# An LSTM with a residual on one core: GpSimd's adds wait for the turned low part of h, and a block's preparation is spread anew over its steps

## The chip, the cores and the metric

The kernel runs on one core of a Trainium2 chip. The metric is the device time of one execution in microseconds. A core has TensorE (PE, matrix products), VectorE (DVE), ScalarE (ACT, functions), GpSimd (POOL) and SyncE (SP, which here only issues DMAs); each runs its own queue of instructions in order, and they meet at semaphores.

## The reference

`x` has 32 sequences of 512 steps of 512 numbers. One LSTM layer runs over it, with `h0` = `cond_1024`, and its output is added to `x`:

```python
xW = jnp.einsum('ntd,dg->ntg', x, Wx) + b
def step(carry, xw_t):
    prev_h, prev_c = carry
    a = xw_t + prev_h @ Wh
    i = jax.nn.sigmoid(a[:, :Hd]);        f = jax.nn.sigmoid(a[:, Hd:2 * Hd])
    o = jax.nn.sigmoid(a[:, 2*Hd:3*Hd]);  g = jnp.tanh(a[:, 3 * Hd:])
    next_c = f * prev_c + i * g
    next_h = o * jnp.tanh(next_c)
    return ((next_h, next_c), next_h)
out = x + hs            # hs: the h of all 512 steps
```

Everything is float32; there are 512 steps that depend on each other.

## The kernel before, in words

The 128 partitions hold 4 slices of 128 hidden units (index j) times 32 sequences. A step's four gates lie in one PSUM bank, `Z[s]`; four steps make a block (TB = 4, s = 0 to 3), and there are 128 blocks. `run_blocks` writes out blocks 0, 1 and the last four and loops over the others two at a time.

Float32 products are made from float16 parts. x, Wx, Wh and h are scaled by powers of two and each is cut in a high and a low part; a product is high x high, high x low and low x high. For every step TensorE does 48 products of the x part (`input_part`, which needs only x and runs ahead) and 48 of the h part (`recurrent_part`: 32 with the high part of h, `hT_hi`, in two halves, then 16 with the low part, `hT_lo`).

A step goes round one ring. TensorE finishes `Z`; ScalarE makes sigmoids and tanh in two halves (`act`, lines 353 and 355); VectorE (`step`, lines 472 to 497) makes `fc`, `ig` and `c` of both halves, ScalarE `tanh_c`, VectorE `h_hi` and its 32 x 32 turn `hT_hi`, half by half, on which the next step's products start; then `h` in float32 (L492), its low part `h_lo` (L494) and the turn `hT_lo` (L497). Line 491 lets `h` of step t be written only when the y add of step t - 2 is through, since the buffer `h32` has two halves. GpSimd adds `x_res` to `h32` (L547, the y add), and SP stores y once a block.

Beside this each block of x is prepared ahead. For block m: `max_of_x` (L387) reduces x to `xmax` on VectorE; `share_xmax` (L518) makes the maximum over the partitions on GpSimd; `scale_block` (L392 to L401) makes the four powers of two from it in four small instructions of VectorE; `turn_x` (L379) turns x into `x_T`; ScalarE cuts `x_hi` (L323, after step s = 1) and GpSimd `x_scaled` (L524) and `x_lo` (L528). During block n, the order after each step is:

- VectorE: s = 0, scales of block n+1; s = 1, turn of n+1; s = 2, maximum of n+2.
- GpSimd: each step's y add; after s = 1, `cut_x_lo` of n+1; after s = 2, `share_xmax` of n+2.

An all-reduce and an ordinary add are different code on GpSimd; the program has an instruction without operands (ISA) ahead of the first of each kind.

Of the kernel before, what the change touches and what calls it, by code (L numbers as in the profile page):

```python
# [15 lines left out]
def lstm_residual(nc, x, h0, Wx, Wh, bias, out):  # L16
# [20 lines left out]
    with ctx:  # L37
# [6 lines left out]
        def sem(name):  # L44
            return ctx.enter_context(nc.semaphore(name))
# [98 lines left out]
        h32_done = sem("h32_done")  # L144
        h_lo_done = sem("h_lo_done")
        hT_lo_done = sem("hT_lo_done")
# [23 lines left out]
        def x_scale(r):  # L170
            return scales[:, r, 0:1].bitcast(F32)
# [10 lines left out]
        def started(value):  # L182
            return not isinstance(value, int) or value > 0
# [189 lines left out]
        def _(v):  # L373
            def turn_x(n, r, count):
                v.wait_ge(x_loaded[r], 16 * NJ * count)
                if started(n):
                    v.wait_ge(x_hi_cut, n)
                    v.wait_ge(x_lo_cut, n)
                nc.vector.transpose(x_T[:, :, :, :].rearrange("p ch t b -> p t ch b"),  # L379
                                    x_in[:, r].rearrange("p t (ch l) -> p t ch l", ch=NCH)).then_inc(x_turned, 1)  # L380

            def max_of_x(n, r, count):
                v.wait_ge(x_loaded[r], 16 * NJ * count)
                if started(n):

                    v.wait_ge(scales_done, n)
                nc.vector.tensor_reduce(xmax[:, :], x_in[:, r].rearrange("p t c -> p (t c)"), AX.X, ALU.max,  # L387
                                        apply_absolute_value=True).then_inc(xmax_done, 1)

            def scale_block(n, r):  # L390
                v.wait_ge(xmax_shared, n + 1)
                nc.vector.tensor_scalar(xfield[:, :], xmax_all[:, :].bitcast(I32), 255 << MANT, None,  # L392
                                        ALU.bitwise_and).then_inc(xfield_done, 1)
                v.wait_ge(xfield_done, n + 1)
                nc.vector.tensor_scalar(xfield_n[:, :], xfield[:, :], float(LOW_FIELD << MANT), -1.0,
                                        ALU.max, ALU.mult).then_inc(xfield_n_done, 1)
                v.wait_ge(xfield_n_done, n + 1)
                nc.vector.tensor_scalar(zs[:, :], xfield_n[:, :], zs_of_x[:, :], zs_of_h[:, :],
                                        ALU.add, ALU.min).then_inc(zs_done, 1)
                v.wait_ge(zs_done, n + 1)  # L400
                nc.vector.scalar_tensor_tensor(scales[:, r], scale_mul[:, :], zs[:, :], scale_add[:, :],  # L401
                                               ALU.mult, ALU.add).then_inc(scales_done, 1)

            def weight_scale(k):

                for ch in range(NCH):
                    v.wait_ge((wx_loaded, wh_loaded)[k][ch], 16 * NJ)
                    nc.vector.tensor_reduce(wmax4[:, k, ch:ch + 1], (wx_raw, wh_raw)[k][:, ch], AX.X, ALU.max,
                                            apply_absolute_value=True).then_inc(wmax4_done, 1)
                v.wait_ge(wmax4_done, NCH * (k + 1))  # L410
                nc.vector.tensor_reduce(wmax[:, k:k + 1], wmax4[:, k], AX.X, ALU.max).then_inc(wmax_done, 1)
                v.wait_ge(wmax_shared, k + 1)
                nc.vector.tensor_scalar(wfield[:, k:k + 1], wmax_all[:, k:k + 1].bitcast(I32), 255 << MANT, None,
                                        ALU.bitwise_and).then_inc(wfield_done, 1)
                v.wait_ge(wfield_done, k + 1)
                nc.vector.tensor_scalar(wfield_c[:, k:k + 1], wfield[:, k:k + 1], float(LOW_FIELD << MANT), None,
                                        ALU.max).then_inc(wfield_c_done, 1)
                v.wait_ge(wfield_c_done, k + 1)
                nc.vector.tensor_scalar(w_scale[:, k:k + 1], wfield_c[:, k:k + 1], -1.0,
                                        float((2 * EXP_ONE + TOP) << MANT), ALU.mult, ALU.add).then_inc(w_scale_done, 1)  # L420

            def cut_w_lo(k, ch):
                lo, hi, raw = (wx_lo, wh_lo)[k], (wx_hi, wh_hi)[k], (wx_raw, wh_raw)[k]
                v.wait_ge((wx_hi_cut, wh_hi_cut)[k], ch + 1)
                for j in range(NJ):
                    cut = nc.vector.scalar_tensor_tensor(as_tiles(lo[:, ch])[:, j], by_tile(raw[:, ch])[:, j],
                                                         w_scale[:, k:k + 1].bitcast(F32), as_tiles(hi[:, ch])[:, j],
                                                         ALU.mult, ALU.subtract)
                cut.then_inc((wx_lo_cut, wh_lo_cut)[k], 1)
# [16 lines left out]
            def prepare():  # L446
                nc.vector.memset(c[:, :], 0.0).then_inc(c_cleared, 1)
                max_of_x(0, 0, 1)
                turn_x(0, 0, 1)
                weight_scale(0)  # L450
                v.wait_ge(h0_loaded, 16 * NJ)
                nc.vector.transpose(h0_T[:, :, :], h0_in[:, :].rearrange("p (ch l) -> p ch l", ch=NCH)).then_inc(h0_turned, 1)
                for ch in range(NCH):
                    cut_w_lo(0, ch)
                weight_scale(1)
                scale_tables()
                scale_block(0, 0)
                max_of_x(1, 1, 1)
                for ch in range(NCH):
                    cut_w_lo(1, ch)  # L460

# [37 lines left out]
            def block(i, n, r, has):  # L499
                for s in range(TB):  # L500
                    step(n * TB + s, s, r)
                    if has(1) and s == 0:
                        scale_block(n + 1, 1 - r)
                    if has(1) and s == 1:
                        turn_x(n + 1, 1 - r, i + 1 + r)
                    if has(2) and s == 2:
                        max_of_x(n + 2, r, i + 2)

            prepare()
            v.wait_ge(c_cleared, 1)  # L510
# [2 lines left out]
        @block_ctx.gpsimd  # L513
        def _(pool):
            def share_xmax(n):
                pool.wait_ge(xmax_done, n + 1)
                pool.sem_inc(xmax_seen, 1)
                nc.gpsimd.partition_all_reduce(xmax_all[:, :], xmax[:, :], P, bass.bass_isa.ReduceOp.max).then_inc(xmax_shared, 1)  # L518

            def cut_x_lo(n, r):  # L520
                pool.wait_ge(x_turned, n + 1)
                pool.wait_ge(scales_done, n + 1)
                pool.sem_inc(scales_seen, 1)
                nc.gpsimd.tensor_scalar(x_scaled[:, :], x_T[:, :, :, :].rearrange("p ch t b -> p (ch t b)"),  # L524
                                        x_scale(r), None, ALU.mult).then_inc(x_scaled_done, 1)
                pool.wait_ge(x_scaled_done, n + 1)
                pool.wait_ge(x_hi_cut, n + 1)
                nc.gpsimd.tensor_tensor(x_lo[:, r], x_scaled[:, :].rearrange("p (ch tb) -> p ch tb", ch=NCH),  # L528
                                        x_hi[:, r], ALU.subtract).then_inc(x_lo_cut, 1)

            for k in range(2):
                pool.wait_ge(wmax_done, k + 1)
                nc.gpsimd.partition_all_reduce(wmax_all[:, k:k + 1], wmax[:, k:k + 1], P,
                                               bass.bass_isa.ReduceOp.max).then_inc(wmax_shared, 1)
            share_xmax(0)
            cut_x_lo(0, 0)
            share_xmax(1)

            def block(i, n, r, has):
                for s in range(TB):  # L540
                    t = n * TB + s
                    pool.wait_ge(h32_done, t + 1)
                    if s == 0:
                        pool.wait_ge(res_loaded[r], (i + 1) * (16 * NJ))
                        if started(i):
                            pool.wait_ge(y_stored[r], i * (16 * NJ))
                    nc.gpsimd.tensor_tensor(y[:, r, s], h32[:, s % 2], x_res[:, r, s], ALU.add).then_inc(y_done, 1)  # L547
                    if has(1) and s == 1:
                        cut_x_lo(n + 1, 1 - r)
                    if has(2) and s == 2:  # L550
                        share_xmax(n + 2)

            run_blocks(pool, block)


# [12 lines left out]
```

## Time and profile before

| | us |
|---|---|
| median of 3 timed runs (lowest, highest) | 2901.87 (2901.34, 2902.7) |
| profiled execution | 2904.1 |
| its span | 2902.2 |
| PE busy | 2738.0 (94%) |
| VectorE busy | 1967.8 (68%) |
| ScalarE busy | 1238.9 (43%) |
| GpSimd busy | 630.4 (22%) |
| chain that ended last | issue 39%, PE 25%, DVE 25%, ACT 6%, POOL 3% |

Busy is the union of an engine's instructions. Matrix products are pipelined, so a busy TensorE need not be at its peak; its granted clock is at the upper of its two levels in every slice but the first. "Issue" is time in which the profile shows nothing that an engine waits for. For GpSimd such idle time stands ahead of the all-reduce and of the y add behind it.

### The profile page before, as it was taken

How to read it: one execution, taken by the hardware profiler on the slowest of the kernel's cores; microseconds unless marked ns; L12 is line 12 of the kernel's file. 1: busy time of each engine (PE TensorE's matmuls, PEld its weight loads, DVE VectorE, ACT ScalarE, POOL GpSimd, SP SyncE). 2: the span in 40 equal slices, each digit the busy share in tenths (PEclk: the TensorE clock that was granted, in tenths of full speed). 3: DMA queues.
4: the chain of work that ended last, by engine and by line, in shares of the span. 5: the costliest groups of instructions: out<-in, count | busy, mean ns of one | idle time of the engine just before them, and what ended most of it. 6: DMA issues, size and time to landing. Idle time of an engine off the chain costs nothing.

```text
span 2902.2 us, 122776 instructions
## 1 busy us (share of the span) xinstructions
PE 2738.0 (94%) x49152; PEld 1276.7 (44%) x49152; DVE 1967.8 (68%) x7481; ACT 1238.9 (43%) x3722; POOL 630.4 (22%) x902
## 2 busy tenths in 40 slices
PE   3999999999999999999999999999999999999998
PEld 0444444444444444444444444444444444444444
DVE  6666666666666666666666666666666666666666
ACT  2444444444444444444444444444444444444444
POOL 0222222222222222222222222222222222222221
PEclk6999999999999999999999999999999999999999
DMA  6111111111111111111111111111111111111110
GB/s 135 35 40 33 33 40 36 33 33 41 35 33 36 40 33 33 43 33 33 37 39 33 33 39 37 33 33 41 35 33 36 40 33 33 41 35 33 36 41 24
DMA packets 223520, 109.94 MB, mean 38 GB/s; under 512 B 25216, under 2 KB 222464, under 8 KB 222464
## 3 DMA queue, kind: packets, MB, share of 16 engines
q1 hardware_dynamic: 223488, 109.48, 15.2%
q8 instruction: 24, 0.39, 0.1%
q14 instruction: 8, 0.07, 0.0%
HBM read 75.83 MB, written 33.55 MB: 38 GB/s over the span
## 4 chain that ended last, share of the span: by engine, by line
issue 39%; PE 25%; DVE 25%; ACT 6%; POOL 3%; POOLq 1%; DMA 0%; DVEq 0%; SPq 0%; ACTq 0%
PE Z L247 25%; DVE h_hi L464 7%; DVE h_lo L494 4%; DVE h L492 3%; DVE x_T L379 3%; ACT tanh_c L359 3%; ACT act L353 3%; POOL y L547 2%; DVE c L479 2%; DVE fc L475 2%; DVE ig L477 1%; DVE xmax L387 1%; DVE c L486 1%; DVE hT_hi L469 1%; POOL xmax_all L518 1%
## 5 line engine op out<-in xcount | busy, mean ns | idle before, releaser
L247 PE MATMUL Z<-wh_hi,hT_hi 128*32 128x512 f16 x8176 | 796.1, 380 | 55.0 <-DVE hT_hi L469 55.0
L353 ACT ACTIVATE act<-Z,scales 128x192 f32<-128x192 f32 x1022 | 427.1, 418 | 926.4 <-PE Z L247 926.4
L247 PE MATMUL Z<-wx_hi,x_hi 128*32 128x512 f16 x8176 | 795.6, 379 | 17.8 <-POOL x_lo L528 17.8
L247 PE MATMUL Z<-wx_lo,x_hi 128*32 128x512 f16 x8176 | 795.6, 379 | 0.0
L247 PE MATMUL Z<-wx_hi,x_lo 128*32 128x512 f16 x8176 | 795.4, 379 | 0.0
L247 PE MATMUL Z<-wh_lo,hT_hi 128*32 128x512 f16 x8176 | 794.6, 379 | 0.0
L247 PE MATMUL Z<-wh_hi,hT_lo 128*32 128x512 f16 x8176 | 532.2, 380 | 55.4 <-DVE hT_lo L497 51.1
L475 DVE TENSOR_TENSOR fc<-act,c 128x64 f32<-128x64 f32 x512 | 115.6, 226 | 672.3 <-ACT act L353 672.3
L547 POOL TENSOR_TENSOR y<-h,x_res 128x128 f32<-128x128 f32 x512 | 228.1, 452 | 1118.1 <-issue 894.5
L464 DVE SCALAR_TENSOR_TENSOR h_hi<-act,scales,tanh_c 128x64 f16<-128x64 f32 x1024 | 392.3, 383 | 113.0 <-ACT tanh_c L359 86.1
L359 ACT ACTIVATE tanh_c<-c 128x64 f32<-128x64 f32 x1024 | 262.4, 256 | 367.5 <-DVE c L486 345.7
L247 PEld LDWEIGHTS Z<-wh_hi,hT_hi 128*32 128x32 f16 x8176 | 217.0, 96 | 337.4 <-DVE hT_hi L469 143.5
L247 PEld LDWEIGHTS Z<-wh_hi,hT_lo 128*32 128x32 f16 x8176 | 194.6, 96 | 348.1 <-DVE hT_lo L497 181.2
L330 ACT ACTIVATE Z<-bias_bc,scales 128x512 f32<-128x512 f32 x511 | 344.4, 674 | 0.0
L247 PEld LDWEIGHTS Z<-wx_hi,x_hi 128*32 128x32 f16 x8176 | 218.6, 97 | 242.8 <-issue 20.5
L355 ACT ACTIVATE act<-Z,scales 128x64 f32<-128x64 f32 x1022 | 320.6, 314 | 0.0
L247 PEld LDWEIGHTS Z<-wx_hi,x_lo 128*32 128x32 f16 x8176 | 218.6, 97 | 223.2 <-issue 0.7
L247 PEld LDWEIGHTS Z<-wx_lo,x_hi 128*32 128x32 f16 x8176 | 218.5, 97 | 222.9 <-issue 0.7
L247 PEld LDWEIGHTS Z<-wh_lo,hT_hi 128*32 128x32 f16 x8176 | 218.1, 97 | 199.3
L494 DVE SCALAR_TENSOR_TENSOR h_lo<-h,scales,h_hi 128x128 f16<-128x128 f32 x512 | 256.1, 500 | 18.1
L469 DVE STREAM_TRANSPOSE hT_hi<-h_hi 128x64 f16<-128x64 f16 x1024 | 246.6, 241 | 17.8
L518 POOL PARTITION_ALL_REDUCE xmax_all<-xmax x128 | 48.4, 378 | 906.8 <-issue 906.8
(51 smaller groups left out, 1683.4 us busy)
## 6 DMA issues: line engine op xcount, KB each, us to landing
x_in<-in_x SPq DMA_DIRECT2D x512, 64.0 KB, 2.1
x_res<-in_x SPq DMA_DIRECT2D x512, 64.0 KB, 2.1
out_y<-y SPq DMA_DIRECT2D x512, 64.0 KB, 1.7
wx_raw<-in_Wx SPq DMA_DIRECT2D x16, 256.0 KB, 8.6
wh_raw<-in_Wh SPq DMA_DIRECT2D x16, 256.0 KB, 18.6
bias_bc<-in_bias SPq DMA_DIRECT2D x4, 64.0 KB, 2.0
h_in<-in_h SPq DMA_DIRECT2D x4, 16.0 KB, 13.4
```

Of the source, the lines that this page charges most:

```text
L247: return nc.tensor.matmul(bank[L * j:L * j + B, :], lhsT, rhs, start=False, stop=last, skip_group_check=True)
L330: nc.scalar.activation(Z[s][:, :], bias_bc[:, :], ACT.Copy, scale=scale).then_inc(bias_placed, 1)
L353: nc.scalar.activation(half_gates(act, a)[:, 0:3], half_gates(Z[s], a)[:, 0:3], ACT.Sigmoid, scale=scale).then_inc(sig_done, 1)
L355: nc.scalar.activation(half_gates(act, a)[:, 3], half_gates(Z[s], a)[:, 3], ACT.Tanh, scale=scale).then_inc(tanh_g_done, 1)
L359: nc.scalar.activation(half(tanh_c, a), half(c, a), ACT.Tanh).then_inc(tanh_c_done, 1)
L379: nc.vector.transpose(x_T[:, :, :, :].rearrange("p ch t b -> p t ch b"), x_in[:, r].rearrange("p t (ch l) -> p t ch l", ch=NCH)).then_inc( ...
L464: nc.vector.scalar_tensor_tensor(half(h_hi, a), half_gates(act, a)[:, 2], h_scale(q), half(tanh_c, a), ALU.mult, ALU.mult).then_inc(h_hi_d ...
L469: nc.vector.transpose(hT_hi[:, NCH // 2 * a:NCH // 2 * (a + 1), :], half(h_hi, a).rearrange("p (ch l) -> p ch l", l=L)).then_inc(hT_hi_don ...
L475: nc.vector.tensor_tensor(half(fc, 0), half_gates(act, 0)[:, 1], half(c, 0), ALU.mult)
L492: nc.vector.tensor_tensor(h32[:, s % 2], act[:, 2 * C:3 * C], tanh_c[:, :], ALU.mult).then_inc(h32_done, 1)
L494: nc.vector.scalar_tensor_tensor(h_lo[:, :], h32[:, s % 2], h_scale(q), h_hi[:, :], ALU.mult, ALU.subtract).then_inc(h_lo_done, 1)
L547: nc.gpsimd.tensor_tensor(y[:, r, s], h32[:, s % 2], x_res[:, r, s], ALU.add).then_inc(y_done, 1)
```

## The change

Three edits. The y add on GpSimd waits for `hT_lo_done`, where it waited for `h32_done`. In the steps of a block VectorE's order becomes: s = 0, turn of n+1; s = 1, nothing; s = 2, maximum of n+2; s = 3, scales of n+2. Ahead of the loops the scales of block 1 are made right after its maximum, and GpSimd's `share_xmax(1)` moves ahead of `cut_x_lo(0)`.

```diff
@@ prepare, on VectorE
                 scale_block(0, 0)
                 max_of_x(1, 1, 1)
+                scale_block(1, 1)
                 for ch in range(NCH):
                     cut_w_lo(1, ch)
@@ block, on VectorE
                     step(n * TB + s, s, r)
                     if has(1) and s == 0:
-                        scale_block(n + 1, 1 - r)
-                    if has(1) and s == 1:
                         turn_x(n + 1, 1 - r, i + 1 + r)
                     if has(2) and s == 2:
                         max_of_x(n + 2, r, i + 2)
+                    if has(2) and s == 3:
+
+                        scale_block(n + 2, r)
@@ GpSimd
             share_xmax(0)
+            share_xmax(1)
             cut_x_lo(0, 0)
-            share_xmax(1)
@@ block, on GpSimd
-                    pool.wait_ge(h32_done, t + 1)
+
+                    pool.wait_ge(hT_lo_done, t + 1)
```

VectorE before, the end of step s = 0 of block 1 and the first instruction of its step s = 1 (`xfield`, `xfield_n`, `zs` and `scales` are the four instructions of `scale_block`):

```order
L497 STREAM_TRANSPOSE hT_lo<-h_lo 128x128 [waits h_lo_done]
L392 TENSOR_SCALAR xfield<-xmax_all 128x1 [waits xmax_shared]
L395 TENSOR_SCALAR xfield_n<-xfield 128x1 [waits xfield_done]
L398 TENSOR_SCALAR zs<-xfield_n,zs_of_x,zs_of_h 128x1 [waits xfield_n_done]
L401 SCALAR_TENSOR_TENSOR scales<-scale_mul,zs,scale_add 128x4 [waits zs_done]
L475 TENSOR_TENSOR fc<-act,c 128x64 [waits sig_done]
```

VectorE after, the end of step s = 3 of block 0 and the first instruction of block 1:

```order
L498 STREAM_TRANSPOSE hT_lo<-h_lo 128x128 [waits h_lo_done]
L392 TENSOR_SCALAR xfield<-xmax_all 128x1 [waits xmax_shared]
L395 TENSOR_SCALAR xfield_n<-xfield 128x1 [waits xfield_done]
L398 TENSOR_SCALAR zs<-xfield_n,zs_of_x,zs_of_h 128x1 [waits xfield_n_done]
L401 SCALAR_TENSOR_TENSOR scales<-scale_mul,zs,scale_add 128x4 [waits zs_done]
L476 TENSOR_TENSOR fc<-act,c 128x64 [waits sig_done]
```

The four instructions of the scales are the same ones; the piece of before stands after step s = 0 of block 1 and makes the scales of block 2, the piece of after stands one step earlier, after s = 3 of block 0, and makes the same scales. The all-reduce that `xmax_shared` stands for follows the reduce of s = 2.

GpSimd, the body of the loop, from the y add of s = 1 to that of s = 3, of after (before has the same rows with `h32_done` in place of `hT_lo_done`):

```order
L550 TENSOR_TENSOR y<-h,x_res 128x128 [waits hT_lo_done]
L526 TENSOR_SCALAR x_scaled<-x_T,scales 128x512 [waits x_turned,scales_done]
L530 TENSOR_TENSOR x_lo<-x_scaled,x_hi 128x512 [waits x_hi_cut,x_scaled_done]
L545 REGISTER_ALU
L550 TENSOR_TENSOR y<-h,x_res 128x128 [waits hT_lo_done]
L518 REGISTER_ALU
L520 ISA [waits xmax_done]
L520 ISA xmax_all<-xmax 128x1
L545 REGISTER_ALU
L550 ISA
L550 TENSOR_TENSOR y<-h,x_res 128x128 [waits hT_lo_done]
```

Nothing moved on GpSimd inside a block; only what the y adds wait for changed, and `x_turned` comes a step earlier.

## Rows read from the trace of the kernel before

**Rows 1.** Waits: engine, line, waited for: us in total, times, longest.

```profile
POOL xmax_all L518 <- issue: 906.8, 127, 7.8
POOL y L547 <- issue: 894.5, 127, 7.8
DVE h L492 <- POOL y L547: 35.1, 84, 1.4
```

**Rows 2.** Timeline of VectorE, two starts of s = 0: start, us, engine, line, operation.

```profile
156.73 0.23 DVE L475 TENSOR_TENSOR fc<-act,c 128x64 f32<-128x64 f32 x1 [1.95 <-ACT act L353]
...
2724.63 0.23 DVE L475 TENSOR_TENSOR fc<-act,c 128x64 f32<-128x64 f32 x1 [1.96 <-ACT act L353]
```

**Rows 3.** Timeline of VectorE, steps s = 3, 0 and the start of 1.

```profile
1411.51 0.23 DVE L475 TENSOR_TENSOR fc<-act,c 128x64 f32<-128x64 f32 x1 [1.04 <-ACT act L353]
...
1411.97 0.22 DVE L479 TENSOR_TENSOR c<-fc,ig 128x64 f32<-128x64 f32 x1
...
1412.85 0.24 DVE L469 STREAM_TRANSPOSE hT_hi<-h_hi 128x64 f16<-128x64 f16 x1
...
1414.03 0.35 DVE L494 SCALAR_TENSOR_TENSOR h_lo<-h,scales,h_hi 128x128 f16<-128x128 f32 x1
1414.42 0.31 DVE L497 STREAM_TRANSPOSE hT_lo<-h_lo 128x128 f16<-128x128 f16 x1
...
1416.68 0.23 DVE L475 TENSOR_TENSOR fc<-act,c 128x64 f32<-128x64 f32 x1 [1.96 <-ACT act L353]
...
1421.87 0.22 DVE L475 TENSOR_TENSOR fc<-act,c 128x64 f32<-128x64 f32 x1 [1.17 <-ACT act L353]
```

**Rows 4.** Timeline of TensorE, high part after s = 2, then high and low after s = 3.

```profile
1408.02 0.40 PE L247 MATMUL Z<-wh_hi,hT_hi 128*32 128x512 f16 x4 [0.47 <-DVE hT_hi L469]
...
1413.42 0.39 PE L247 MATMUL Z<-wh_hi,hT_hi 128*32 128x512 f16 x4
...
1415.14 1.04 PE L247 MATMUL Z<-wh_hi,hT_lo 128*32 128x512 f16 x16
```

**Rows 5.** Timeline of VectorE, step s = 2 ahead of it.

```profile
1405.61 0.23 DVE L475 TENSOR_TENSOR fc<-act,c 128x64 f32<-128x64 f32 x1 [1.09 <-ACT act L353]
...
1406.62 1.05 DVE L464 SCALAR_TENSOR_TENSOR h_hi<-act,scales,tanh_c 128x64 f16<-128x64 f32 x1
...
1407.73 0.23 DVE L469 STREAM_TRANSPOSE hT_hi<-h_hi 128x64 f16<-128x64 f16 x1
...
1408.90 0.65 DVE L494 SCALAR_TENSOR_TENSOR h_lo<-h,scales,h_hi 128x128 f16<-128x128 f32 x1
1409.59 0.31 DVE L497 STREAM_TRANSPOSE hT_lo<-h_lo 128x128 f16<-128x128 f16 x1
1409.82 0.64 DVE L387 TENSOR_REDUCE xmax<-x_in 128x1 f32<-128x512 f32 x1
```

**Rows 6.** Timeline of GpSimd in the same block.

```profile
1404.76 1.58 POOL L524 TENSOR_SCALAR x_scaled<-x_T,scales 128x512 f32<-128x512 f32 x1 [1.40 <-DVE x_T L379]
1406.42 1.17 POOL L528 TENSOR_TENSOR x_lo<-x_scaled,x_hi 128x512 f16<-128x512 f32 x1
1408.95 0.46 POOL L547 TENSOR_TENSOR y<-h,x_res 128x128 f32<-128x128 f32 x1 [1.35 <-DVE h L492]
1416.56 0.38 POOL L518 PARTITION_ALL_REDUCE xmax_all<-xmax  x1 [7.16 <-issue]
```

**Rows 7.** Timeline of GpSimd, block 0.

```profile
72.14 0.38 POOL L518 PARTITION_ALL_REDUCE xmax_all<-xmax  x1 [5.87 <-issue]
80.08 0.86 POOL L547 TENSOR_TENSOR y<-h,x_res 128x128 f32<-128x128 f32 x2 [7.57 <-issue]
```

**Rows 8.** Timeline of VectorE, block 0.

```profile
72.55 0.15 DVE L392 TENSOR_SCALAR xfield<-xmax_all 128x1 int32<-128x1 int32 x1 [1.35 <-POOL xmax_all L518]
...
73.24 0.22 DVE L401 SCALAR_TENSOR_TENSOR scales<-scale_mul,zs,scale_add 128x4 int32<-128x4 int32 x1
...
80.54 0.49 DVE L486 TENSOR_TENSOR c<-fc,ig 128x64 f32<-128x64 f32 x1
```

## The prediction

> **What bounds the kernel now.** I read the list of waits first. VectorE's first instruction of a step waits for ScalarE, ScalarE for TensorE, so the work goes round one ring per step; off the ring GpSimd shows two large idle sums that no engine explains: 906.8 us ahead of the all-reduce and 894.5 us ahead of the y add behind it, 127 times each, 7.14 and 7.04 us a time. VectorE waits 35.1 us for y adds [rows 1]. Then the length of a block of four steps: two `fc` rows at the start of a step s = 0, 116 blocks apart, give (2724.63 - 156.73) / 116 = 22.14 us [rows 2].
>
> Then the timeline of one block. The steps s = 3 and s = 0 are quiet: `fc` at 1411.51, 1416.68 and 1421.87, 10.36 us for two, 5.18 each [rows 3]. In such a step `hT_hi` starts 1.34 us after `fc` and `hT_lo` 2.91; TensorE takes the high part of h at 1413.42, 1.91 after `fc`, and the low part 1.72 later, back to back with its x part. Where it has to wait, it starts 0.29 after the turn's start (1407.73 to 1408.02) [rows 3, 4, 5]. So TensorE is the bound of a quiet step, and VectorE's chain has 1.91 - 1.34 - 0.29 = 0.28 us to spare; for the low part some 0.3. From the high part's start to the next `fc` it is 1416.68 - 1413.42 = 3.26. Four quiet steps would be 20.72; the block loses 22.14 - 20.72 = 1.42. Of this, s = 2 loses 5.90 - 5.18 = 0.72: `h_hi` takes 1.05 us there while GpSimd's `x_lo` runs, and `h_lo` 0.65 beside the y add [rows 5, 6]. s = 1 loses the other 0.70: there `h` waits for the late y add of s = 3, behind the all-reduce.
>
> **What the change does in a block.** Call X the end of the `xmax` reduce of s = 2: 1409.82 + 0.64 = 1410.46 [rows 5]. The all-reduce starts at 1416.56 and ends at 1416.94, X + 6.48 (the 127 waits give the same: 7.14 less the 1.05 from the y add's end to X, plus 0.38). The next y add comes 7.04 later on average, at X + 13.52 [rows 1, 6]. Neither piece is touched: the all-reduce still waits for the same reduce and has a y add ahead of it and one behind [rows 6].
>
> *The scales at s = 3 (126 times).* In the old place, after `hT_lo` of s = 0, the maximum is long there. In the new one VectorE comes to `xfield` at about X + 4.3 (1.11 + 2.91 + 0.31, below) and the maximum comes at X + 6.48. All that VectorE does next, step s = 0 first of all, is queued behind it. `xfield` starts 0.03 after the all-reduce, `scales` 0.69 after `xfield`, and ends 0.22 later [rows 7, 8]; an instruction that waits for nothing starts about 0.08 before the end of the one ahead, so `fc` of s = 0 is at 6.48 + 0.03 + 0.69 + 0.15 = X + 7.35. Undisturbed it would be: the turn of s = 2, plus 0.29 + 3.26 to `fc` of s = 3, against 1.57 + 0.23 + 0.64 from the same turn to X; that is X + 1.11, and one quiet step more is X + 6.29. It is 1.06 late, 0.28 of it spare, and about 0.07 comes back because ScalarE's results are all there when the late step starts: stall **0.71** per block.
>
> *The old loss of s = 1 goes.* The next `fc` is at 7.35 + 1.56 + 3.26 = X + 12.17. The late y adds start at X + 13.52, 1.35 after it, the one that `h` needs ends at 1.80, and `h` is due at about 2.24. No wait. But the two adds now lie beside `c` and the second `h_hi`. At 80.08 such a pair made `c` take 0.49 (the other `c` of its step starts are 0.23) [rows 7, 8]. With the adds 1.0 to 1.2 after `fc` the first half slips a little past its spare time; later than that only the second `h_hi` slips, 0 to 0.25, inside its own. I take **0.03** of stall and 0.1 of slip for `hT_lo`; bounds 0 and 0.15.
>
> *s = 1 to s = 2.* The y add of s = 1 waits for `hT_lo`: 2.91 + 0.31 + 0.08 = 3.30 after `fc`, ends at 3.76. Behind it on GpSimd stands `x_scaled`, which no longer waits for `x_T` (turned a step earlier; `x_hi` too is ready in time), and takes 1.58; `x_lo` follows 0.08 later [rows 6]: at 5.42, with the slip 5.5. The `fc` of s = 2 is at 5.18, so `x_lo` starts 0.24 to 0.5 into the step, 0.33 taken, instead of 0.81. In the old place the blocked `h_hi` ended 1.25 after `x_lo`'s start (1406.42 to 1407.67). Now it is the first `c` (due 0.46 to 0.69 into the step) that is held, until 0.33 + 1.25 = 1.58: 0.89 late, less 0.28, stall 0.61. If `c` gets in first, the second `fc` is held instead, and the stall is about 0.5; with the whole slip and `c` held it is 0.77. `h_lo` loses its 0.30 of collision (0.65 against 0.35), so the low part adds nothing. I take **0.60**, bounds 0.50 and 0.77.
>
> At this place the Trainium skill says more than the rows. The rows show `x_scaled` from 1404.76 to 1406.34 beside the `fc` at 1405.61, which takes 0.23 as in a quiet step, so it holds up nothing, while `x_lo` holds `h_hi` [rows 3, 5, 6]. The page "SBUF — State Buffer", section "Who interferes with whom", says that a VectorE instruction with two inputs in SBUF contends with any GpSimd instruction that reads SBUF, and that the loser is blocked for the whole of it. By that rule `x_scaled` too would hold `fc` of s = 2, now that it ends at 5.34 and not clear of it; that is the third rival.
>
> *The rest.* The y add of s = 2 now runs beside the reduce (the reduce has one input; no row shows such an instruction slowed) and ends at about X; if the code for the all-reduce waited for it, that is 0 to 0.05. SP's orders: the load of x behind an earlier `x_T` still stands behind the store that waits for the late y add, so it goes out after it, for data needed some 20 us later; hidden. Head: one more set of scales ahead of the low cut of Wh (0.69 + 0.22, and the all-reduce's 0.38 before it), and GpSimd's first x work behind a second all-reduce; in return no wait for the maximum in step 0: +1 us, bounds 0 and 2. Tail: the last y add waits for `hT_lo` instead of running beside `h_lo`: 0.35 + 0.31 + about 0.05, +0.7 us.
>
> **The sum.** New block 20.72 + 0.71 + 0.03 + 0.60 = 22.06; before 22.14. 126 x -0.077 = -9.7 us, head and tail +1.7: -8 us. The profiled execution took 2904.1 us with a span of 2902.2; the median of the timed runs is 2901.87, and -8 from there (or from the execution, less its 2.2 over that median) gives **2894 us**. The stall moves far more than it shrinks: 0.70 at s = 1 becomes 0.71 at s = 0.
>
> **The rivals.**
> 1. *No wait at s = 3.* If the maximum came before VectorE asks, the 0.71 would be gone: 2894 - 126 x 0.71 = 2805. For it: 0.38 us of work only. Against: 127 waits of 7.14 us, and the all-reduce had all its inputs at X in each; nothing loads its code earlier than before. Chance 0.05.
> 2. *`c` gets in ahead of `x_lo`, or the y add starts the GpSimd chain sooner.* Then s = 2 loses 0.50 and no more: 22.14 - 0.18 a block, 2882. For it: at 0.46 against 0.33 to 0.5 it is close. Chance 0.14.
> 3. *GpSimd's x work costs more in its new place (the slower side).* Its chain now falls on the first two-input instructions of s = 2. Where the blocking starts before `ig` or `fc` has gone, the whole front slips, by 1.05 against the 0.89 above; with the adds of s = 3 and s = 0 costing 0.15 at s = 1, that is 22.06 + 0.17 + 0.12 = 22.35, +36 us, 2930; the first piece alone is 2915. It decides from 0.08 us of added stall a block on. For it: four of the seven instructions there have two inputs. Against: `x_scaled` beside `fc` at full speed. By the page's rule above it would be the first piece. Chance 0.22, centre 2915.
> 4. *The all-reduce comes later*, because the y add now ends at X, or because loading its code takes longer: each 0.1 us is a full 0.1 of stall at s = 0, since nothing is spare there, 12.6 us in all; 0.15 gives 2913. Against: in before the y add is through 1.05 us ahead of X and the code still comes only after X, so its start hangs on the reduce. Chance 0.11.
>
> **How the numbers follow.** A change of this kernel can be told from none by about 0.2%, 5.8 us: 2896.1 and 2907.7 are the edges. The forecast has 0.48; its terms' errors add up to some 10 us, so of it 0.24 is faster, 0.16 the same, 0.08 slower; its own range is 2882 to 2908. With rivals 1 and 2 (all faster but 0.02) and 3 and 4 (slower but 0.05): faster 0.41, same 0.23, slower 0.36. The sum of lowest bounds (0.66 + 0 + 0.50) is 2872, of the highest (0.78 + 0.15 + 0.77) 2940; I cut both ends: 2866 to 2924, which leaves rival 1 and the worst of rival 3 out.
>
> **What the new profile would show.** `xfield` in 126 waits for the all-reduce, 2.2 us each, and a step s = 0 of about 5.9 us; no wait of `h` for a y add, a step s = 1 near 5.2; y adds that start behind `hT_lo`; `h_lo` at 0.35 mean instead of 0.50; `c` or the second `fc` of s = 2 at about 1.1 us instead of `h_hi`; a step s = 2 of 5.7 to 5.9. The forecast is wrong if the maximum arrives by X + 4, if s = 1 still stalls, or if s = 2 goes over 6.0.

## The result, and the profile after

The changed kernel took 2938.27 us (median of 4, 2932.42 to 2941.39) against 2902.28 for before on the same chip: ratio 1.0119, interval 1.01 to 1.0138. It is 1.2% slower; 2894 was forecast, and the time lies outside the range of 2866 to 2924. The profiled execution took 2932.42 with a span of 2930.5, 28.3 over before's.

The list of waits of the changed kernel (engine, line, waited for: us, times, longest) answers to [rows 1]:

```profile
POOL y L550 <- issue: 884.9, 126, 7.7
POOL xmax_all L520 <- issue: 777.2, 126, 6.6
...
DVE xfield L392 <- POOL xmax_all L520: 277.4, 127, 2.7
...
DVE fc L476 <- issue: 18.6, 60, 0.3
```

The wait of `h` for a y add is gone, as forecast, and `xfield` waits 2.2 us a time (127 times, the one at the head among them), as forecast. The last row has no counterpart in before: 60 times, 0.31 us, VectorE waits for nothing that the profile shows. Its place is seen in the timeline of VectorE (start, us, engine, line, operation), at the end of two neighbouring blocks, and the two block starts 116 apart that answer to [rows 2]:

```profile
163.10 0.23 DVE L476 TENSOR_TENSOR fc<-act,c 128x64 f32<-128x64 f32 x1 [0.34 <-issue]
...
1389.81 0.22 DVE L401 SCALAR_TENSOR_TENSOR scales<-scale_mul,zs,scale_add 128x4 int32<-128x4 int32 x1
1389.95 0.22 DVE L476 TENSOR_TENSOR fc<-act,c 128x64 f32<-128x64 f32 x1
...
1411.60 0.15 DVE L392 TENSOR_SCALAR xfield<-xmax_all 128x1 int32<-128x1 int32 x1 [2.33 <-POOL xmax_all L520]
...
1412.29 0.22 DVE L401 SCALAR_TENSOR_TENSOR scales<-scale_mul,zs,scale_add 128x4 int32<-128x4 int32 x1
1412.82 0.23 DVE L476 TENSOR_TENSOR fc<-act,c 128x64 f32<-128x64 f32 x1 [0.31 <-issue]
...
2753.62 0.22 DVE L476 TENSOR_TENSOR fc<-act,c 128x64 f32<-128x64 f32 x1 [0.31 <-issue]
```

`fc` follows `scales` by 0.14 at one block and by 0.53 at the next. What lies in the longer gap are the records of line 192, the loop, between 1405 and 1440 (engine, operation, duration in ns, first and last start):

```profile
L192 DVEq COMPARE_BRANCH  x1: 56/56/56, 1412.4 to 1412.4; - x1
L192 DVEq FUSED_REGOPS  x1: 85/85/85, 1412.7 to 1412.7; - x1
```

The branch itself is short; 0.25 us without any record lie between it and the register operation that opens the next round. A block is (2753.62 - 163.10) / 116 = 22.33 us, 0.19 more than before. In s = 2 the timelines of VectorE and of GpSimd answer to [rows 5, 6]:

```profile
1400.31 0.23 DVE L476 TENSOR_TENSOR fc<-act,c 128x64 f32<-128x64 f32 x1 [1.69 <-ACT act L353]
...
1400.92 1.18 DVE L482 TENSOR_TENSOR fc<-act,c 128x64 f32<-128x64 f32 x1
...
1402.49 0.23 DVE L470 STREAM_TRANSPOSE hT_hi<-h_hi 128x64 f16<-128x64 f16 x1
...
1403.66 0.35 DVE L495 SCALAR_TENSOR_TENSOR h_lo<-h,scales,h_hi 128x128 f16<-128x128 f32 x1
...
1404.28 0.64 DVE L387 TENSOR_REDUCE xmax<-x_in 128x1 f32<-128x512 f32 x1
```

```profile
1398.70 0.46 POOL L550 TENSOR_TENSOR y<-h,x_res 128x128 f32<-128x128 f32 x1 [1.96 <-DVE hT_lo L498]
1399.14 1.58 POOL L526 TENSOR_SCALAR x_scaled<-x_T,scales 128x512 f32<-128x512 f32 x1
1400.80 1.22 POOL L530 TENSOR_TENSOR x_lo<-x_scaled,x_hi 128x512 f16<-128x512 f32 x1
1404.44 0.46 POOL L550 TENSOR_TENSOR y<-h,x_res 128x128 f32<-128x128 f32 x1 [2.42 <-DVE hT_lo L498]
1411.19 0.38 POOL L520 PARTITION_ALL_REDUCE xmax_all<-xmax  x1 [6.30 <-issue]
1418.39 0.87 POOL L550 TENSOR_TENSOR y<-h,x_res 128x128 f32<-128x128 f32 x2 [6.82 <-issue]
```

`x_lo` starts 0.49 into the step and now holds the second `fc` until its own end; `h_lo` is back at 0.35. So it is in 94 of the 116 blocks from block 6 on, with `x_lo` 0.50 into the step on average. In the other 22 `x_lo` comes at 0.32 and holds the `c` ahead of it:

```profile
908.74 1.22 DVE L480 TENSOR_TENSOR c<-fc,ig 128x64 f32<-128x64 f32 x1
```

The y add no longer meets `h_lo`.

From the VectorE timelines of all runs I took the mean distance from the first `fc` of a step to that of the next, over 116 blocks. The column s = 3 holds what VectorE does behind `hT_lo` of s = 3, so also the wait for the maximum:

| kernel | s = 0 | s = 1 | s = 2 | s = 3 | block | ratio to before (interval) |
|---|---|---|---|---|---|---|
| before | 5.18 | 5.88 | 5.89 | 5.18 | 22.14 | |
| forecast for the change | 4.82 | 5.21 | 5.78 | 6.24 | 22.06 | 0.997 |
| changed | 4.85 | 5.28 | 5.76 | 6.44 | 22.33 | 1.0119 (1.01 to 1.0138) |
| e1, wait only | 5.18 | 5.47 | 5.69 | 5.18 | 21.52 | 0.9709 (0.9694 to 0.9724) |
| e2, order only | 4.85 | 5.46 | 5.66 | 6.57 | 22.53 | 1.0157 (1.0141 to 1.0172) |
| e4, scales back | 5.18 | 5.36 | 5.78 | 5.18 | 21.50 | 0.9707 (0.969 to 0.9724) |
| e8, branch first | 4.84 | 5.25 | 5.77 | 6.27 | 22.14 | 1.0008 (0.9999 to 1.0017) |
| e5, x_lo on VectorE | 4.85 | 5.25 | 5.18 | 6.19 | 21.46 | 0.969 (0.9675 to 0.9705) |
| e6, four h32 | 5.18 | 5.24 | 5.92 | 5.18 | 21.52 | 0.9723 (0.9708 to 0.9738) |
| e7, all | 5.18 | 5.18 | 5.18 | 5.18 | 20.72 | 0.9369 (0.9354 to 0.9383) |

The kernel before ran at 2902 to 2914 us on the chips used, so ratios are compared, not times.

### The profile page after: what moved, and what is told of

Same layout as the page of the kernel before. It is cut to its first block, busy times and chain, and to the rows that moved or that the text cites. A ratio compares the mean times of both kernels' runs of the same rounds, so it can differ in the third digit from the quotient of the medians.

```text
span 2930.5 us, 122772 instructions
## 1 busy us (share of the span) xinstructions
PE 2725.3 (93%) x49152; PEld 1279.9 (44%) x49152; DVE 1904.7 (65%) x7481; ACT 1243.4 (42%) x3722; POOL 637.8 (22%) x902
## 4 chain that ended last, share of the span: by engine, by line
PE 34%; issue 31%; DVE 26%; ACT 5%; POOL 2%; POOLq 1%; DVEq 1%; DMA 1%; SPq 0%
PE Z L247 34%; DVE fc L482 4%; DVE h_hi L465 4%; DVE xmax L387 3%; ACT tanh_c L359 3%; DVE c L480 2%; ACT act L353 2%; DVE fc L476 2%; DVE ig L478 2%; POOL xmax_all L520 2%; DVE h_lo L495 2%; DVE c L487 2%; DVE zs L398 1%; DVE hT_hi L470 1%; DVE h L493 1%
## 5 line engine op out<-in xcount | busy, mean ns | idle before, releaser
L476 DVE TENSOR_TENSOR fc<-act,c 128x64 f32<-128x64 f32 x512 | 114.8, 224 | 529.4 <-ACT act L353 510.8
L465 DVE SCALAR_TENSOR_TENSOR h_hi<-act,scales,tanh_c 128x64 f16<-128x64 f32 x1024 | 308.9, 302 | 106.8 <-ACT tanh_c L359 86.2
L247 PEld LDWEIGHTS Z<-wh_hi,hT_lo 128*32 128x32 f16 x8176 | 216.0, 96 | 225.6 <-DVE hT_lo L498 81.2
L482 DVE TENSOR_TENSOR fc<-act,c 128x64 f32<-128x64 f32 x512 | 210.7, 412 | 0.0
```

The source lines that it names most:

```text
L247: return nc.tensor.matmul(bank[L * j:L * j + B, :], lhsT, rhs, start=False, stop=last, skip_group_check=True)
L465: nc.vector.scalar_tensor_tensor(half(h_hi, a), half_gates(act, a)[:, 2], h_scale(q), half(tanh_c, a), ALU.mult, ALU.mult).then_inc(h_hi_d ...
L476: nc.vector.tensor_tensor(half(fc, 0), half_gates(act, 0)[:, 1], half(c, 0), ALU.mult)
L482: nc.vector.tensor_tensor(half(fc, 1), half_gates(act, 1)[:, 1], half(c, 1), ALU.mult)
```

## The experiments

**The two halves of the change.** e1 is before with the new wait only; e2 is the changed kernel with the old wait.

e1, against before (in all diffs here, ... stands for lines left out):

```diff
-                    pool.wait_ge(h32_done, t + 1)
+                    pool.wait_ge(hT_lo_done, t + 1)
```

> Only the y add's wait is changed (hT_lo instead of h32); the order of the preparation is that of before. Theory A (the added wait by itself gains, the move of the scales loses): s = 1 falls from 5.88 to about 5.56 (h_lo back to 0.35, h still waits for the late y add), s = 2 from 5.89 to about 5.67 (h_lo back to 0.35, h_hi still held by x_lo); 126 x -0.55 = -69 us: about 2834. Theory B (the wait costs time because the x work behind it on GpSimd starts later): above 2902.

Measured 2828.64 us, ratio 0.9709 where 2834 is 0.977: theory A. The block is 21.52 us, expected 21.59, s = 1 being 0.09 shorter than I had it. The added wait is a gain by itself. `h_lo`, 0.65 beside the y add at s = 1 and s = 2 of before, is 0.35 again. In the timeline of VectorE, step s = 1 of e1:

```profile
1411.61 0.28 DVE L492 TENSOR_TENSOR h<-act,tanh_c 128x128 f32<-128x128 f32 x1
1411.93 0.35 DVE L494 SCALAR_TENSOR_TENSOR h_lo<-h,scales,h_hi 128x128 f16<-128x128 f32 x1
```

e2, against the changed kernel:

```diff
-                    pool.wait_ge(hT_lo_done, t + 1)
+                    pool.wait_ge(h32_done, t + 1)
```

> Only the new order of the preparation; the y add still waits for h32. Theory A: VectorE still waits 2.2 us for the maximum at s = 3, so s = 3 to s = 0 stays at about 6.44 and the time stays over 2902. The y add of s = 1 starts 0.7 us earlier, so x_lo ends 0.7 earlier in s = 2: s = 2 falls from 5.76 to about 5.58, h_lo is 0.65 beside the adds; in all 10 to 20 us under the changed kernel, about 2920. Theory B (added wait is the loss): at or under 2902.

Measured 2959.98 us, ratio 1.0157: the sign is A's, the size is not; I expected e2 under the changed kernel and it came out above it. s = 2 did fall (5.66), since `x_lo` ends earlier. But with the old wait `h_lo` of s = 2 takes 0.65 and pushes the `xmax` reduce back by 0.30 against `hT_hi`. About 0.21 of that stays in s = 2, because the next `fc` comes later too (3.78 behind `hT_hi` and not 3.57). The other 0.09 brings X nearer to the `fc` of s = 3 (1.04 ahead of it and not 1.13), and the maximum, on which `fc` of s = 0 now hangs, comes another 0.03 later: s = 3 grew by 0.12 to 0.13. s = 1 grew by 0.18, with its own `h_lo` at 0.65. I had left out that what delays X in the new order delays the ring. In the timeline of VectorE, step s = 2 of e2:

```profile
1434.03 0.83 DVE L476 TENSOR_TENSOR fc<-act,c 128x64 f32<-128x64 f32 x1 [1.61 <-ACT act L353]
...
1437.09 0.65 DVE L495 SCALAR_TENSOR_TENSOR h_lo<-h,scales,h_hi 128x128 f16<-128x128 f32 x1
1438.01 0.65 DVE L387 TENSOR_REDUCE xmax<-x_in 128x1 f32<-128x512 f32 x1
```

By blocks the wait alone is -0.62 us, the order alone +0.40, both +0.19 where the sum would be -0.22. By steps, in the old order the wait gains 0.41 at s = 1 and 0.20 at s = 2. In the new one it gains 0.18 at s = 1 and about 0.12 at s = 3, and loses 0.10 at s = 2, where it also moves `x_lo` from before the step into it.

**The scales at s = 3.** e4 has the new wait and the early turn, the scales in their old place and the head of before. Against the changed kernel, on VectorE:

```diff
                     if has(1) and s == 0:
+                        scale_block(n + 1, 1 - r)
                         turn_x(n + 1, 1 - r, i + 1 + r)
...
-                    if has(2) and s == 3:
-                        scale_block(n + 2, r)
```

> The changed kernel with the scales of the next block back at s = 0 (ahead of the early turn of x) and the head as before; the y adds still wait for hT_lo. Theory: s = 3 and s = 0 are quiet again (5.18), the wait of h for the late y add comes back at s = 1 (about 5.41), s = 2 stays at 5.75; block 21.52, about 2825. Rival (the early turn and the early x work of GpSimd are what costs): it stays near 2938 or at least over 2902.

Measured 2828.15 us, ratio 0.9707, with s = 3 and s = 0 at 5.18, s = 1 at 5.36 and s = 2 at 5.78, each within 0.05 of what was expected. The early turn costs nothing against e1 (0.9707 and 0.9709). The loss is the scales' place (with the head that goes with it).

**The 0.39 us at every second block.** First by the length of the loops' body:

```diff
-                for r in range(BODY):
-                    n = i * BODY + r
-                    block(i, n, r, ...)
-            last = NB // BODY
+                for q in range(4):
+                    n = i * 4 + q
+                    block(i * 2 + q // 2, n, q % 2, ...)
+            last = NB // 4
```

> The changed kernel with four blocks in the body of the loops on every engine instead of two: 29 ends of the loop instead of 60. Theory (the 0.39 us between scales and fc at every second block is VectorE's branch at the loop's end, which nothing covers any more): it falls on every fourth block only, 31 x 0.39 = 12 us less, about 2926. Rival (the gap belongs to the second buffer r = 1 or to a late result): gap at every second block as before, 2938.

Measured 3076.28 us, ratio 1.0541 (1.052 to 1.0562): the time answers neither. The timeline of VectorE does, inside the body and at its end:

```profile
1459.90 0.22 DVE L401 SCALAR_TENSOR_TENSOR scales<-scale_mul,zs,scale_add 128x4 int32<-128x4 int32 x1
1460.04 0.22 DVE L476 TENSOR_TENSOR fc<-act,c 128x64 f32<-128x64 f32 x1
...
1482.35 0.22 DVE L401 SCALAR_TENSOR_TENSOR scales<-scale_mul,zs,scale_add 128x4 int32<-128x4 int32 x1
1485.89 0.23 DVE L476 TENSOR_TENSOR fc<-act,c 128x64 f32<-128x64 f32 x1 [3.32 <-ACT act L353]
```

The gap is 0.14 at three blocks of four, for both buffers, and large at the fourth: it belongs to the loop's end. Away from there a block took 22.05 us (6.28, 4.84, 5.18 and 5.75, one after another); the second and third blocks of a body have a mean of 22.1. But the end of a body of four blocks costs microseconds by itself. After its branch VectorE has no record for 3.05 us on average, where it was 0.25 with two blocks. Inside the first step behind that end it stops once more:

```profile
1488.23 0.22 DVE L482 TENSOR_TENSOR fc<-act,c 128x64 f32<-128x64 f32 x1 [1.73 <-issue]
```

TensorE, which had just waited 2.46 us for `hT_hi`, then had a granted clock of 0.50 from 1490 to 1492 us, the lower of its two levels, and 1.00 again from 1494. So a part of the time is the clock after the stop. The queues of the page show what else is new (queue, kind: packets, MB, share), e3:

```profile
q8 instruction: 440, 7.21, 0.9%
q14 instruction: 156, 1.28, 0.1%
```

With two blocks in the body the same row of the changed kernel is:

```profile
q8 instruction: 24, 0.39, 0.1%
```

The control is before with the same edit, e9:

> The kernel before with four blocks in the body of the loops instead of two, as a control for the same edit in the changed kernel, which took 138 us longer instead of 12 us shorter. Theory (the end of the longer body stops the engines for some 5 us, whatever the order inside): about 29 x 4.5 us more than before, ratio about 1.045. Rival (the long stop comes from the wait for the maximum next to the loop's end): ratio 0.998 to 1.002.

Measured 3001.81 us, ratio 1.03 (1.028 to 1.032), less than the expected 1.045, also with 440 packets: 89 us over 29 ends, 3 us each, against some 5 in e3. The stop at a long body's end is there without the change too, though it costs more with it: in e3 the step behind the end takes 7.7 us where 4.84 is usual, in e9 it keeps its 5.2. That loading instructions is what the engines wait for fits the packets; no run shows it directly.

So the test was made again without touching the body's length. In e8 VectorE has the same instructions in the same order, and only its branch stands elsewhere:

```diff
             def block(i, n, r, has):
+                if r == 0 and has(1) and started(n):
+                    scale_block(n + 1, 1)
                 for s in range(TB):
...
-                    if has(2) and s == 3:
+                    if has(2) and s == 3 and r == 0:
                         scale_block(n + 2, r)
```

> The changed kernel; of two blocks in the loops' body, the scales after the second one are written at the top of the body instead of at its end, so VectorE's instructions come in the same order but the branch of its loop stands ahead of the wait for the maximum instead of behind the scales. Theory (the loop's end, uncovered, is the term that the prediction lacked): fc 0.14 after scales at every block instead of 0.53 at every second; 60 x 0.39 = 23 us, and some 5 us at s = 1, where the late y adds meet later instructions; ratio to before about 1.002 instead of 1.012. Rival (the gap comes from something else at the change of buffers): 1.012.

Measured 2912.08 us, ratio 1.0008 (0.9999 to 1.0017). The gap is 0.14 at every block; in the timeline of VectorE:

```profile
1379.97 0.22 DVE L401 SCALAR_TENSOR_TENSOR scales<-scale_mul,zs,scale_add 128x4 int32<-128x4 int32 x1
1380.11 0.22 DVE L476 TENSOR_TENSOR fc<-act,c 128x64 f32<-128x64 f32 x1
```

1.1% of the time, nearly all that the change lost, was the place of a branch. In e8 the same branch runs while VectorE waits for the maximum anyway.

**x_lo in s = 2.** e5 is the changed kernel with the low part of x cut by VectorE in one instruction behind s = 1, as it cuts `h_lo`:

```diff
+            def cut_x_lo(n, r):                       # VectorE
+                v.wait_ge(x_hi_cut, n + 1)
+                nc.vector.scalar_tensor_tensor(x_lo[:, r], x_T..., x_scale(r), x_hi[:, r],
+                                               ALU.mult, ALU.subtract).then_inc(x_lo_cut, 1)
...
+                    if has(1) and s == 1:
+                        cut_x_lo(n + 1, 1 - r)
...
-            def cut_x_lo(n, r):                       # GpSimd: x_scaled, x_lo
...
```

> The changed kernel with x_lo cut by VectorE in one instruction after step s = 1; GpSimd has no x_scaled and x_lo any more. Theory (in s = 2 x_lo on GpSimd holds VectorE's c and fc, 0.58 a block): s = 2 falls to 5.18, 126 x 0.58 = 73 us and 4 at the head; ratio about 0.986. Rival (s = 2 is long because x_lo is late for TensorE or because of the reduce): s = 2 stays over 5.6.

Measured 2819.65 us, ratio 0.969; s = 2 is 5.18 and the mechanism is the theory's. The gain over the changed kernel is 4.2% where 2.6% was expected: s = 3 fell by 0.25 too, since in a quiet s = 2 X lies 1.38 ahead of the next `fc` and not 1.13, and the head is shorter. In the timeline of VectorE:

```profile
1412.00 0.71 DVE L406 SCALAR_TENSOR_TENSOR x_lo<-x_T,scales,x_hi 128x512 f16<-128x512 f32 x1
```

0.71 us on VectorE replace 1.58 and 1.22 on GpSimd and the hold of 0.95.

**The wait of h for the late y add.** e6 is before with `h32` in four buffers:

```diff
-        h32 = sb("h32", [P, 2, C])
+        h32 = sb("h32", [P, TB, C])
...
-                if started(t - 1):
-                    v.wait_ge(y_done, t - 1)
+                if started(t - 3):
+                    v.wait_ge(y_done, t - 3)
```

> The kernel before with four buffers for h32 instead of two, so h waits for the y add of four steps ago. Theory (the wait for the late y add is part of the 0.70 that s = 1 loses in before): h of s = 1 never waits for an add, s = 1 falls from 5.88 to about 5.45, ratio about 0.981; h and h_lo still run beside the late adds. Rival (s = 1 is long only by the port, the wait costs nothing): ratio 0.995 to 1.

Measured 2828.15 us, ratio 0.9723; s = 1 at 5.24, lower than the expected 5.45. Without the wait nearly all of the loss of s = 1 is gone. But it isn't the wait's alone: `h_lo` of s = 1 fell with it (0.47 on average, 0.65 in before), and e1, which keeps the wait, took 0.41 of the 0.70 away. The two delays lie one behind the other ahead of `hT_lo`, and either edit takes more than half.

**All together.** e7 is before with the new wait, both preparations of x behind s = 0, `x_lo` on VectorE, four buffers.

> Before with: y adds wait for hT_lo; scales and turn of the next block both after s = 0; x_lo on VectorE after s = 1; four buffers for h32. Theory (the block is 20.72 of TensorE and the rest is waits and the port): s = 3, 0 and 2 at 5.18, s = 1 at 5.2 to 5.3, block about 20.8, 168 us less than before; ratio about 0.943. Rival (another wait takes the place, such as x_hi late for VectorE): over 0.96.

Measured 2725.65 us, ratio 0.9369, where about 0.943 was expected. It beats before by 6.3% and the changed kernel by 7.4%. All four steps are quiet. TensorE's share in the page of e7:

```profile
PE 2671.8 (98%) x49152; PEld 1320.8 (48%) x49152; DVE 1862.9 (68%) x7609; ACT 1243.7 (46%) x3722; POOL 332.7 (12%) x646
```

## Why the prediction was wrong

The forecast was a small difference of two large terms, the old loss of s = 1 that goes and the new one at s = 3, and both mechanisms were right. A third cost, which the sum does not have, turned the sign. Point by point:

- *Quiet step 5.18, four of them 20.72.* Right: e7 is exactly that block.
- *Maximum at X + 6.48, wait at s = 3.* Right: all-reduce end at X + 6.52 on average, `xfield` 0.03 behind. s = 3 takes 6.29 in the first of two blocks against 6.24.
- *`fc` 0.15 behind `scales`.* **The step that failed.** It holds at every second block (0.14). At the other the loop ends there, and `fc` comes 0.53 behind: the sum put VectorE's branch at nothing, without a reason. The trace of before could not show this as a loss, since behind `hT_lo` of s = 3 VectorE waits about 1.95 us for ScalarE in any case [rows 2, 3]; I had read that cover as idle time and not asked what the change leaves uncovered, although in the program the end of the loop stands right behind the moved scales of its second block. Cost by e8 against the changed kernel: 22.333 - 22.136 = 0.197 a block, some 25 us: 0.175 at s = 3, where the half of 0.39 is 0.195, and 0.035 at s = 1, less 0.015 at s = 2.
- *s = 1, no wait, 0.03 of stall.* The wait is gone. The stall is 0.10: the later `fc` stands nearer to the late adds, which hold the first `h_hi` in 55 of 116 blocks and the second `c` in 59 (23 and 50 in e8). e8 has a stall of 0.07.
- *s = 2, 0.60.* 0.58, in part by luck. The sum has the first `c` held, with a stall of 0.61; that is 22 of 116 blocks, with 0.63. In the other 94 it is the second `fc`, as in the second rival, which priced it at 0.50 and had `x_lo` at 0.33; `x_lo` came at 0.50 there and the stall was 0.57. `x_scaled` beside `fc` at 1400.31 held nothing, so the third rival's first piece didn't happen; the time came near 2930 by another way.
- *s = 0.* 4.85 against 4.82. The prediction also speaks of a step s = 0 of about 5.9; from `fc` to `fc`, as its own sums have it, the stall lies in s = 3.
- *Head and tail, +1.7.* They took 3.7 in the profiled execution. The tail is as worked out (last y add 0.7 later against its step). The head cost more than the 1 us forecast: s = 0 of block 0 took 10.44 us against 5.94, its `x_lo` being 5.3 later, and the blocks behind it gave only a part back. At the head GpSimd's first `x_scaled`, beside VectorE's cuts of Wh, took 6.23 us where it took 2.52 in before. In the timeline of GpSimd, before and changed:

```profile
62.44 2.52 POOL L524 TENSOR_SCALAR x_scaled<-x_T,scales 128x512 f32<-128x512 f32 x1 [9.00 <-issue]
...
64.05 6.23 POOL L526 TENSOR_SCALAR x_scaled<-x_T,scales 128x512 f32<-128x512 f32 x1 [7.03 <-issue]
```

The sum of the spans: -8 forecast; +24.8 for the loop's end (0.197 x 126), +9.5 for the rest of the block (0.075 x 126), +2 at head and tail: 28.3, as measured. The median lies 5.9 above the profiled execution, which no run takes apart. The ratios of the timed runs put the loop's end at 32 us (1.0119 against 1.0008), the blocks of the profiled executions at 25. Without it the time would have been 2905 to 2913, inside the range.

## What to carry to other kernels

When work that waits is moved to the end of a step, look at everything that used to run in the idle time there: a loop's branch costs nothing under a 2 us wait and 0.39 us an iteration when it stands behind the last wait of the ring. Put a branch ahead of a wait, not behind it. And take a change of two parts apart before judging it: one half here was worth 2.9% and the other cost 1.6%. Where the forecast is a small difference of two large terms, a forgotten term of 0.2 us a block decides the sign.

## What the runs showed of the hardware

- A loop body of four blocks made the program load 7.21 MB of instructions in 440 packets instead of 0.39 MB in 24, and each end of the loop stopped the ring for about 3 us (before) to 5 us (changed). With two blocks 12 of the 24 packets lie in the first 165 us of the trace and 12 in the last 95; nothing was loaded in between.
- On VectorE the end of a loop round put 0.39 us between two instructions (0.53 against 0.14), of which the branch's own record takes 0.06.
- GpSimd's two-input `x_lo` held VectorE's two-input instructions to its own end plus about 0.08 (`fc`: 1402.10, `x_lo`: 1402.02). Beside its one-input `x_scaled` they kept their usual length, 241 of 242 in the changed kernel; the one held was a `c` in block 0, with 0.59. The other way round, beside VectorE's gapless cuts of Wh, the first `x_scaled` took 6.2 to 6.4 us in the changed kernel, e2, e3 and e8, and 1.6 to 2.7 in before, e1, e4, e6 and e9, whose cuts lay beside it too. Which of them gets through is not settled.
- The idle time ahead of the first add behind an all-reduce is about as long as the one ahead of the all-reduce: 7.04 us and about 6.1. Nothing in the profile names what fills either.
